# Attention with a layer norm beside a routed FFN: weighted values and row sums issued in groups of four units, exponentials issued per head, transposed maxima placed in another PSUM bank

**Profile.** How to read it: one execution, slowest core, us unless ns; L and a number is a source line. 1 busy time by engine, 2 the same in 40 slices (tenths; PEclk the granted TensorE clock), 3 DMA queues, 4 the chain that set the end, 5 groups by cost and what they waited for, 6 DMA issues and landing times.

```text
span 1184.4 us, 17869 instructions
## 1 busy us (share of the span) xinstructions
PE 1097.9 (93%) x5472; PEld 719.4 (61%) x5472; DVE 858.1 (72%) x1253; ACT 547.4 (46%) x779; POOL 749.0 (63%) x410
## 2 busy tenths in 40 slices
PE   1989998579999999999999999999999999999997
PEld 1878887345565656565656565746565666566553
DVE  7999992666776776768677867787677677766632
ACT  2534453025545454545454545454545454545553
POOL 5446461117776676667766766676758585758665
PEclk9989999679999999999999999999999999999998
DMA  5332221565444544454454535543645364535400
GB/s 191 125 123 108 89 90 42 136 146 132 95 96 105 143 112 95 105 136 111 94 133 107 120 85 134 114 113 85 147 111 120 85 142 104 116 84 115 110 19 18
DMA packets 86425, 128.37 MB, mean 108 GB/s; under 512 B 27497, under 2 KB 45418, under 8 KB 85870
## 3 DMA queue, kind: packets, MB, share of 16 engines
q1 hardware_dynamic: 86382, 127.85, 44.2%
HBM read 22.43 MB, written 16.78 MB: 33 GB/s over the span
## 4 chain that ended last, share of the span: by engine, by line
PE 73%; DVE 5%; issue 1%; SPq 1%; DMA 1%; POOL 1%; ACT 0%; DVEq 0%; POOLq 0%; ACTq 0%
PE a_bank_o L1214 20%; PE a_bank_s L1200 12%; PE a_bank_m L1175 10%; PE a_bank_s L1201 9%; PE a_bank_f L1111 8%; PE a_bank_f L1140 7%; PE a_bank_d L1225 5%; PE a_bank_f L1128 2%; DVE a_straight L968 1%; DVE a_mx L991 1%; DVE a_ks L983 1%; DMA a_swapped<-a_qs 1%; POOL a_psum L807 0%; DVE a_q L947 0%; ACT a_p L910 0%
## 5 line engine op out<-in xcount | busy, mean ns | idle before, releaser
L991 DVE TENSOR_REDUCE a_mx<-a_bank_m 128x2 f32<-128x1024 f32 x251 | 306.3, 1220 | 215.4 <-PE a_bank_m L1175 215.4
L910 ACT ACTIVATE a_p<-a_bank_s 128x1024 f32<-128x1024 f32 x256 | 262.7, 1026 | 357.4 <-PE a_bank_s L1201 342.1
L807 POOL TENSOR_TENSOR a_psum<-a_psum,a_p 128x1024 f32<-128x1024 f32 x128 | 308.8, 2413 | 24.1 <-ACT a_p L910 18.4
L803 POOL TENSOR_TENSOR a_psum<-a_p 128x1024 f32<-128x1024 f32 x64 | 157.3, 2458 | 250.6 <-PE a_bank_d L1225 132.5
L1214 PE MATMUL a_bank_o<-a_p,a_v 128*64 128x512 f32 x1024 | 253.7, 611 | 0.1
L1200 PE MATMUL a_bank_s<-a_q,a_k 68*128 68x512 f32 x512 | 219.5, 429 | 2.7 <-DVE a_mx L991 1.4
L1201 PE MATMUL a_bank_s<-a_q,a_k 128*128 128x512 f32 x512 | 204.0, 398 | 0.0
L1175 PE MATMUL a_bank_m<-a_k,a_q 66*128 66x512 f32 x502 | 166.6, 413 | 23.9 <-DVE a_mx L991 17.1
L1200 PEld LDWEIGHTS a_bank_s<-a_q,a_k 68*128 68x128 f32 x512 | 97.0, 189 | 135.2 <-issue 85.7
L1214 PEld LDWEIGHTS a_bank_o<-a_p,a_v 128*64 128x64 f32 x1024 | 64.1, 138 | 122.2 <-issue 119.1
L1175 PEld LDWEIGHTS a_bank_m<-a_k,a_q 66*128 66x128 f32 x502 | 90.8, 192 | 56.4 <-DVE a_mx L991 29.3
(11 more groups left out here) (159 smaller groups left out, 1678.8 us busy)
## 6 DMA issues: line engine op xcount, KB each, us to landing
a_q<-a_qs SPq DMA_DIRECT2D x128, 256.0 KB, 4.4
a_swapped<-a_qs SPq DMA_DIRECT2D x128, 128.0 KB, 2.3
a_q<-a_qs SPq DMA_DIRECT2D x128, 128.0 KB, 2.3
a_k<-a_ks SPq DMA_DIRECT2D x96, 128.0 KB, 4.0
kept_xT<-scratch_xt SPq DMA_DIRECT2D x8, 1024.0 KB, 5.0
x<-in_x SPq DMA_DIRECT2D x8, 512.0 KB, 5.4
scratch_xt<-xTh SPq DMA_DIRECT2D x8, 512.0 KB, 2.9
scratch_xt<-xTl SPq DMA_DIRECT2D x8, 512.0 KB, 3.6
```

The costliest lines, as they stand in the source:

```text
L803: pool.tensor_tensor(psum[:], p[:, 0], p[:, 1], ALU.add).then_inc(psum_done, 1)
L807: pool.tensor_tensor(psum[:], psum[:], p[:, kt], ALU.add).then_inc(psum_done, 1)
L910: act.activation(p[:, kt], bank_s[:], ACT.Exp).then_inc(exp_done, 1)
L991: dve.tensor_reduce(mx[:, parity, 2 * i:2 * i + 2], bank[:], axis=AX.X, op=ALU.max).then_inc(max_done, 1)
```

**Timings so far.**

| what | before |
|---|---|
| median of 3 runs | 1184.22 us (1183.1 to 1185.74) |
| the profiled execution's own time | 1186.23 us |
| its span in the trace | 1184.4 us |
| granted TensorE clock, mean over the span | 0.975 |
| busy: TensorE / VectorE / ScalarE / GpSimd | 1097.9 / 858.1 / 547.4 / 749.0 us |
| chain that ended last, TensorE's share | 73% |

**Computes.**

```python
# B, L, D = 8, 512, 256; H, KV, HD = 16, 4, 64; S = 512, F = 1024, all float32
def attention(x):                      # x is the layer norm of the input
    q, k, v = heads(x @ Wq), heads(x @ Wk), heads(x @ Wv)
    k, v = repeat(k, H // KV), repeat(v, H // KV)
    q = q * cos + rotate_half(q) * sin
    k = k * cos + rotate_half(k) * sin
    attn = einsum('bhqd,bhkd->bhqk', q, k) / sqrt(HD) + slopes * (key_pos - query_pos)
    out = einsum('bhqk,bhkd->bhqd', softmax(attn, axis=-1), v)
    return merge_heads(out) @ Wo

def ffn(h):                            # the half of the tokens with the top scores goes through the FFN
    top_scores, top_idx = top_k(h @ w_router, S // 2)
    y = gelu(h[top_idx] @ W1 + b1) @ W2 + b2
    return h.at[top_idx].add(sigmoid(top_scores) * y)

result = x + attention(layernorm(x)) + ffn(layernorm(x))
```

**Patch.** The weighted values of four units of a pair of heads are always issued together, at units 0 and 4 of a step, and their row sums right behind them; that gives 8 groups a batch. The exponentials of a unit are two instructions, one for each head of 128x512, each with a signal of its own, and the scores of each head wait for and signal that head's part alone. The transposed maxima go to `bank_o` in place of `bank_d`, and the transposition stands behind the unit's maxima matmuls rather than ahead of them.

```diff
--- before.py
+++ after.py
@@ -608,24 +608,6 @@
 
         return not (is_last(b) and g >= 2)
 
-    HELD = ((2, 3, 6, 7), (1, 2, 4, 5), (2, 3, 6, 7), (1, 2, 5))
-
-    def holds_values(b, g, u):
-
-        if u not in HELD[g]:
-            return False
-        if isinstance(b, int) and b == 0 and (g, u) in ((0, 6), (0, 7)):
-            return False
-        return not is_last(b) or (g, u) in ((0, 2), (0, 3), (0, 6), (0, 7), (1, 1), (2, 6), (2, 7), (3, 1))
-
-    def odd_sums(g):
-
-        return 1 if g % 2 == 0 else 0
-
-    def even_sums(g):
-
-        return 5 if g % 2 == 0 else 6
-
     CONSTANTS = 16 * 2
     stage = p[:].rearrange("p t h l -> p (t h l)")[:, 0:PAIRS * D]
...
@@ -661,7 +643,7 @@
 
             sp.wait_ge(q_hi, 2 * f + n + 1)
             if past(f, 4):
-                sp.wait_ge(score_mm, UNITS * (f - 3))
+                sp.wait_ge(score_mm, 2 * UNITS * (f - 3))
             for j in range(2):
                 sp.dma_start(q1[0:HD, g, 2 * n + j].bitcast(F32),
                              qs[j * HD:(j + 1) * HD, f % 2, n].bitcast(F32)).then_inc(q1_in[g][n], 16)
...
@@ -797,12 +779,12 @@
 
             n, kt, r = UNITS * s + u, u % TT, 2 * s + u // TT
             if kt == 1:
-                pool.wait_ge(exp_done, n + 1)
+                pool.wait_ge(exp_done, 2 * (n + 1))
                 if past(r, 1):
                     pool.wait_ge(den_mm, r)
                 pool.tensor_tensor(psum[:], p[:, 0], p[:, 1], ALU.add).then_inc(psum_done, 1)
             elif kt > 1:
-                pool.wait_ge(exp_done, n + 1)
+                pool.wait_ge(exp_done, 2 * (n + 1))
                 pool.wait_ge(psum_done, 3 * r + kt - 1)
                 pool.tensor_tensor(psum[:], psum[:], p[:, kt], ALU.add).then_inc(psum_done, 1)
 
@@ -901,13 +883,14 @@
                 before = (b, g - 1) if g else (b - 1, KV - 1)
                 for u in range(UNITS):
                     n, kt, r = UNITS * s + u, u % TT, 2 * s + u // TT
-                    act.wait_ge(score_mm, n + 1)
                     if past(b, 1) or n >= TT:
                         act.wait_ge(pv_mm, n - TT + 1)
                         act.wait_ge(psum_done, 3 * (r - 1) + max(kt, 1))
                     if isinstance(b, int) and b == 0 and n < 1:
                         act.wait_ge(w_lo, 1)
-                    act.activation(p[:, kt], bank_s[:], ACT.Exp).then_inc(exp_done, 1)
+                    for j in range(2):
+                        act.wait_ge(score_mm, 2 * n + j + 1)
+                        act.activation(p[:, kt, j], bank_s[:, j], ACT.Exp).then_inc(exp_done, 1)
                     if u == 0 and (past(b, 1) or g > 0):
                         output_raw(2 * s - 1)
                     if u == 1 and g == 2 and not is_last(b):
@@ -995,9 +978,9 @@
             dve.wait_ge(maxT_mm, f + 1)
             if past(f, 1):
                 dve.wait_ge(max_in, MAX_IN * f)
-            dve.tensor_scalar(nmh[:], bank_d[:, 0:P], -1.0, None, ALU.mult).then_inc(neg_hi, 1)
+            dve.tensor_scalar(nmh[:], bank_o[:, 0:P], -1.0, None, ALU.mult).then_inc(neg_hi, 1)
             dve.wait_ge(neg_hi, f + 1)
-            dve.scalar_tensor_tensor(out=nml[:], in0=bank_d[:, 0:P], scalar=-1.0, in1=nmh[:].bitcast(F32),
+            dve.scalar_tensor_tensor(out=nml[:], in0=bank_o[:, 0:P], scalar=-1.0, in1=nmh[:].bitcast(F32),
                                      op0=ALU.mult, op1=ALU.subtract).then_inc(neg_lo, 1)
 
         def normalize(r, half):
@@ -1178,11 +1161,10 @@
 
         def transpose_maxima(f, parity):
             pe.wait_ge(max_done, UNITS * (f + 1))
-            if past(f, 2):
-                pe.wait_ge(o_done, 2 * (f - 1))
             if past(f, 1):
+                pe.wait_ge(raw_done, 2 * f - 1)
                 pe.wait_ge(neg_lo, f)
-            pe.transpose(bank_d[:, 0:P], mx[:, parity], ident[:]).then_inc(maxT_mm, 1)
+            pe.transpose(bank_o[:, 0:P], mx[:, parity], ident[:]).then_inc(maxT_mm, 1)
 
         def scores(b, g, u):
 
@@ -1191,36 +1173,36 @@
                 pe.wait_ge(max_in, MAX_IN * (s + 1))
                 pe.wait_ge(k2_in[g], K2_IN * (b + 1))
                 pe.wait_ge(q2_in[g % 2], Q2_IN * (2 * b + g // 2 + 1))
-            if past(b, 1) or g > 0 or u > 0:
-                pe.wait_ge(exp_done, UNITS * s + u)
-            else:
+            if not (past(b, 1) or g > 0 or u > 0):
                 pe.wait_ge(max_done, UNITS + UNITS - AHEAD)
             for j in range(2):
+                if past(b, 1) or g > 0 or u > 0:
+                    pe.wait_ge(exp_done, 2 * (UNITS * s + u) + j - 1)
                 h = 2 * (u // TT) + j
                 pe.matmul(bank_s[:, j], k1[0:ROWS, g, kt * P:(kt + 1) * P], q1[0:ROWS, g, h], start=True, stop=False)
                 last = pe.matmul(bank_s[:, j], k2[:, g, kt * P:(kt + 1) * P], q2[:, g % 2, h], start=False, stop=True)
-            last.then_inc(score_mm, 1)
+                last.then_inc(score_mm, 1)
 
         def weighted_values(b, g, u):
 
             s = 4 * b + g
             kt, r = u % TT, 2 * s + u // TT
-            pe.wait_ge(exp_done, UNITS * s + u + 1)
+            pe.wait_ge(exp_done, 2 * (UNITS * s + u + 1))
             if u == 0:
                 pe.wait_ge(v_in[g], V_IN * (b + 1))
+            if u == TT:
+                pe.wait_ge(neg_lo, s + 1 if is_last(b) and g == KV - 1 else s + 2)
             if kt == 0 and past(r, 1):
                 pe.wait_ge(raw_done, r)
             for j in range(2):
                 last = pe.matmul(bank_o[j * HD:(j + 1) * HD], v[:, g, kt], p[:, kt, j], start=(kt == 0), stop=(kt == TT - 1))
             last.then_inc(pv_mm, 1)
 
-        def row_sums(r, transposed):
+        def row_sums(r):
 
             pe.wait_ge(psum_done, 3 * (r + 1))
             if past(r, 1):
                 pe.wait_ge(o_done, r)
-            if transposed is not None:
-                pe.wait_ge(neg_lo, transposed + 1)
             for j in range(2):
                 last = pe.matmul(bank_d[j * HD:(j + 1) * HD], ones[:], psum[:, j], start=True, stop=True)
             last.then_inc(den_mm, 1)
@@ -1289,16 +1271,15 @@
                     after_output(b, 0, 2 + n)
                 queries((g + 3) % KV, n)
 
-            done = -1
             for g in range(KV):
                 s = 4 * b + g
                 nxt = not is_last(b)
                 for u in range(UNITS):
                     scores(b, g, u)
+                    if (m := max_unit(b, g, u)):
+                        maxima(*m)
                     if u == 5 and not (is_last(b) and g == KV - 1):
                         transpose_maxima(s + 1, (g + 1) % 2)
-                    if (m := max_unit(b, g, u)):
-                        maxima(*m)
                     if g % 2 == 1 and u < 2:
                         output_part(g, u + 2)
                     if u in (2, 3) and g == 1 and nxt:
@@ -1317,27 +1298,19 @@
                         values(u - 5)
                     if u in (6, 7) and g % 2 == 0:
                         output_part(g, u - 6)
-                    if holds_values(b, g, u):
-                        continue
-                    if u == odd_sums(g) and g % 2 == 0 and (past(b, 1) or g > 0):
-                        row_sums(2 * s - 1, None)
-                    if u == even_sums(g) and g % 2 == 1:
-                        row_sums(2 * s, s + 1 if nxt or g < KV - 1 else None)
-                    upto = UNITS * g + u - (0 if (g, u) == (1, 3) and nxt else 1)
-                    for n in range(done, upto + 1):
-                        if n >= 0:
-                            weighted_values(b, n // UNITS, n % UNITS)
-                        elif past(b, 1):
-                            weighted_values(b - 1, KV - 1, UNITS - 1)
-                    done = upto + 1
-                    if u == odd_sums(g) and g % 2 == 1:
-                        row_sums(2 * s - 1, None)
-                    if u == even_sums(g) and g % 2 == 0:
-                        row_sums(2 * s, s + 1)
+                    if u == 0 and (past(b, 1) or g > 0):
+                        for n in range(TT, UNITS):
+                            weighted_values(b if g else b - 1, (g - 1) % KV, n)
+                        row_sums(2 * s - 1)
+                    if u == TT:
+                        for n in range(TT):
+                            weighted_values(b, g, n)
+                        row_sums(2 * s)
 
         batches(pe, body)
-        weighted_values(B - 1, KV - 1, UNITS - 1)
-        row_sums(2 * STEPS - 1, None)
+        for n in range(TT, UNITS):
+            weighted_values(B - 1, KV - 1, n)
+        row_sums(2 * STEPS - 1)
         last_output()
```

More of the change, by code:

```diff
@@ L697, in place_q2 @@
             if past(f, 2):
-                sp.wait_ge(score_mm, UNITS * (f - 1))
+                sp.wait_ge(score_mm, 2 * UNITS * (f - 1))
             heads = q2[:, slot].rearrange("p (n j) l -> p n j l", j=2)
```

**After the run.** Slower: a run takes 2.9% more time than it did.

| what | before | after |
|---|---|---|
| median | 1184.98 us (4 runs, 1183.1 to 1186.84) | 1218.54 us (4 runs, 1217.86 to 1220.43) |
| ratio to before | | 1.029, 95% interval 1.0269 to 1.0311: slower |
| span of the profiled execution | 1184.4 us | 1218.6 us |
| a batch in the middle, from one transposition of maxima to the fourth behind it | 115.8 us | 119.3 us |
| groups of weighted values and row sums in such a batch | 17 | 8 |

The last row adds up, over the 32 units of a batch, how far the maxima matmuls start behind the last matmul of the scores beyond the usual 0.235 us.

A forecast was written before the change was run, and what follows sets the result against it. TensorE was taken to set the time in the attention phase; 5.5 us a batch of waits less 1.8 for switches gave net 3.7, some 26 us slower over seven and a half batches: 1209 us, 8 in 10 between 1188 and 1226.

The forecast's parts named there:

- The bound: Attention phase: TensorE sets the time, standing still only 11.5 us between 300 and 1140 us, all for VectorE's maxima.
- The round of the maxima buffer: Seven units a batch with 1.4 us of work: round 1.93 us or more, at least 0.5 us lost in each.
- all waits on the maxima: TensorE waiting on the one buffer of the maxima: about 5.5 us a batch more, after setting off the existing wait.
- The slow sums: VectorE sums of 2.85 us between two reductions: among the operations making a bare stretch lose 1 to 2 us.
- The price of a switch: TensorE's queue around weighted values: about 0.2 us for each group; 17 groups become 8, saving 1.8 us a batch.
- The start: First attention steps: no term of their own; net 3.7 us a batch over seven and a half batches, some 26 us slower.
- The exponentials: Split exponentials: add ScalarE work with slack and shorten the scores' loop; no size given.

**Why the prediction was right, and where a term was mis-sized.**

**The main cause.** The change made the kernel 33.6 us slower (1184.98 to 1218.54 us) because it made TensorE wait for VectorE. TensorE's maxima matmuls (raw scores from which the maxima of the softmax are taken) have one buffer, and VectorE must reduce it before the next unit may write it. Before, a unit that had neither a projection nor an output part had weighted values to fill the reduction's time; grouped in fours, they left seven units of a batch with 1.4 us of work against a round of the buffer (write, reduction, next write) of 1.93 us, and more where VectorE does something else between two reductions. The waits ahead of the maxima matmuls rose from 2.0 to 7.5 us in a batch, and TensorE's idle time for VectorE's maxima between 300 and 1140 us from 11.5 to 39.7 us. With VectorE's reductions and rotation sums shortened and the negation of the transposed maxima out of the way, the grouped kernel took 1154.7 us, faster than the ungrouped one with the reduction shortened, which has no waits on the maxima (1162.1 us); so it is VectorE's queue, and not the groups, that makes the change slower. Shortening the reduction alone was not enough: the grouped kernel then took 1182.0 us, 20 us more than the ungrouped one, with 3.4 us of waits on the maxima left in a batch. The move of the transposed maxima to another bank was not tried by itself; from 300 to 1140 us the trace of the kernel after names no wait of TensorE for that bank.

**The bound was named rightly.** The prediction said that TensorE sets the time and that its waits are for VectorE's maxima. TensorE's busy time did not change (1097.9 and 1096.5 us), the span grew by 34.2.

**The round of the maxima buffer was right.** It forecast 1.93 us or more, and at least 0.5 us lost in each of seven units. The pitch of maxima was 1.93 to 1.95 us in three such units, with an idle VectorE, 0.50 to 0.52 us of wait. The other four lost more: 1.15 and 1.17 us where VectorE had the negation ahead of the reduction, 0.67 and 0.83 us where it had two products of the rotation of queries, 0.68 us each. For all waits on the maxima it forecast 5.5 us a batch more; 5.46 were measured (7.47 less 2.0), and the seven units by themselves make 5.3.

**The slow sums were on the list, but cost little that is new.** The prediction counted VectorE's sums of the rotation among what makes a stretch without filler lose 1 to 2 us. In the batch read, no unit without filler stood behind one. The longest wait of a batch, 1.65 us from start to start (1.48 of idle), did come where two sums stood between reductions, but in a unit that has a projection, and the kernel before waits at the same place for 1.65 us of idle, behind sums of 2.68 and 1.78 us. TensorE there, first before and then after:

```profile
674.99 0.73 PE L1175 MATMUL a_bank_m<-a_k,a_q 66*128 66x512 f32 x2 [1.65 <-DVE a_mx L991]
...
692.93 0.73 PE L1158 MATMUL a_bank_m<-a_k,a_q 66*128 66x512 f32 x2 [1.48 <-DVE a_mx L974]
```

New by slow sums are two waits of 0.2 and 0.3 us in units that have a projection. The two sums took 1.75 and 1.79 us in the kernel after; one took 0.68 us elsewhere in it. Timelines of VectorE and GpSimd:

```profile
688.27 1.75 DVE L951 TENSOR_TENSOR a_straight<-a_straight,a_swapped 128x512 f32<-128x512 f32 x1
689.95 1.79 DVE L966 TENSOR_TENSOR a_ks<-a_ks,a_vs 128x512 f32<-128x512 f32 x1
...
686.74 2.73 POOL L789 TENSOR_TENSOR a_psum<-a_psum,a_p 128x1024 f32<-128x1024 f32 x1
689.44 1.75 POOL L766 TENSOR_TENSOR a_qs<-a_straight,a_qs 128x512 fp32r<-128x512 f32 x1
```

The first sum ends at 690.02, 0.55 us behind GpSimd's addition (689.47), the second at 691.74, 0.55 us behind GpSimd's subtraction (691.19). It is so throughout: from 300 to 1100 us each of the 33 slow sums of the kernel before and of the 40 of the kernel after ends 0.55 to 0.56 us behind the end of a GpSimd operation, and none of the others, of 0.68 us, has such an end inside it. The Trainium skill, SBUF — State Buffer, section "SBUF: two separate sides", says that a VectorE operation with two SBUF inputs and a GpSimd operation that reads SBUF lock a shared pair of ports for the whole instruction; it also says that the operation that starts first gets the pair and the other is blocked. By that rule the loser waits it out, and these rows agree.

**The price of a switch was too small.** The prediction took 0.2 us for each group of weighted values, 1.8 us a batch. It read the delay into the group and the one between the first two matmuls of the scores behind it, 0.1 us each, and missed that the last matmuls of a group also take 0.1 us longer until the scores start. Added up from the starts of TensorE's instructions in one batch, these delays came to 5.8 us before and 3.0 after: 2.8 us for nine groups, 0.3 each. With no weighted values held back in the kernel before (31 groups in place of 17), a batch took 118.6 us, against 113.3 for the kernel before with the reduction over half the keys, which like it has no waits on the maxima to speak of: 0.38 us for each of 14 groups more. The Trainium skill, TensorEngine Tiling (Array Packing), section "Key Properties", says that changing the tiling mode drains the TensorE; the weighted values and row sums load weights of 64 columns and all others 128, and the delays on both sides of a group agree with that; their size is measured here.

**Costs were left out that nearly made up for it.** Behind a wait the next matmul starts 0.57 us after the maxima matmuls and not 0.46. And once a batch, behind a transposition, TensorE now also waits for VectorE's product of the rotation of queries before it may write the projections' bank:

```profile
732.18 0.63 PE L1158 MATMUL a_bank_m<-a_k,a_q 66*128 66x512 f32 x2
733.10 0.74 PE L1111 MATMUL a_bank_f<-kept_Wvh,kept_xT 128*128 128x256 f32 x4 [0.29 <-DVE a_qs L946]
```

The projection starts 0.92 us behind the maxima matmuls, 0.46 more than usual; with the transposition back ahead of the maxima this wait is gone. Added up in the same way, both come to 0.9 us a batch, so the restarts are some 0.4 of it. The sum of a batch in the middle is 5.5 for waits on the maxima and 0.9 for these two, less 2.8 for the switches: 3.6 us, and 3.55 was measured (119.34 less 115.79). The forecast was 3.7. That it came so near is luck: an error of 1.0 us (the switches) and one of 0.9 us (what was left out), with opposite signs.

**The start was mis-sized.** The prediction spread its 3.7 us evenly over seven and a half batches and gave 26 us for it; the product is 27.8, and its forecast of 1209 us is 25 us above the time before. The spans of the profiled executions differ by 34.2 us. Six batches in the middle gave 19.8 of it (six times 3.55 us, less 1.7 us because the granted clock fell twice there in the kernel before and once in the kernel after), what follows them 3.5, and the first five steps of the attention 10.9 where the pace of the middle would be 4.4. There the granted clock stayed at its lower level for longer. Stretches of TensorE, first of the kernel before, then of the kernel after (us, busy us, granted clock, DMA share, GB/s):

```profile
260.00:280.00 20.00, 20.00 (x75) 0.88 0.62 145
280.00:300.00 20.00, 19.19 (x78) 1.00 0.61 132
300.00:320.00 20.00, 20.00 (x84) 1.00 0.48 107
```

```profile
260.00:280.00 20.00, 19.59 (x67) 0.78 0.62 146
280.00:300.00 20.00, 18.53 (x63) 0.83 0.54 120
300.00:320.00 20.00, 19.18 (x74) 0.92 0.36 79
```

A granted clock of 0.83 over 20 us is a mix of 2.4 and 1.2 GHz that does the work of 16.6 us. Over the three stretches the kernel after lost 9.4 us of full speed (4.4, 3.4 and 1.6), the one before 2.4: 7 us, which is about the excess of the start (10.9 less 4.4). The other runs fit. The grouped and the ungrouped kernel, both with the reduction over half the keys, were within 2 us of each other after five steps, and their mean granted clock from 240 to 380 us was 0.94 in both. The three grouped kernels with whole reductions had 0.88 or 0.89 there, all five others 0.94 or 0.95. So the low clock goes with the waits; that they cause it is argued from this, not shown by a run of its own.

**The exponentials** got no number in the prediction, only that the split shortens the scores' loop. It does more: with whole exponentials the grouped kernel took 1249.3 us, 31 us more; in the profiled executions, which differ by 27 us, a lower granted clock (0.962 against 0.970) makes about 11 of it.

**What to carry to other kernels.**

A filler that looks movable on one engine can be what hides another engine's round trip. Before regrouping, write down for each single-buffered bank the round from write to reader to write again, add what else stands in the reader's queue there, and compare it with the least work that the writer will have between two writes, not with the average. Here nine saved switches of 0.3 us were worth 2.8 us a batch, and seven units left without filler cost nearly all of 5.5 us of waits, with 0.9 more for restarts and a wait on a second bank.

**What was not expected of the hardware.**

- One wait can be paid twice. In the grouped kernel with the short reduction TensorE stood still for 1.46 us, and then sixteen matmuls of weighted values took 5.35 us in place of 3.65. Its stretches (us, busy us of TensorE, weight loads, VectorE, ScalarE and GpSimd, granted clock, DMA share, GB/s):

```profile
655.00:669.00 14.00, 12.50 (x52) 7.19 (x48) 10.21 (x11) 8.02 (x15) 9.22 (x5) 1.00 0.72 167
669.00:673.00 4.00, 4.00 (x13) 1.23 (x14) 3.16 (x5) 1.60 (x3) 4.00 (x4) 0.57 0.11 23
673.00:690.00 17.00, 16.51 (x93) 10.59 (x89) 7.54 (x14) 6.88 (x13) 10.32 (x6) 1.00 0.60 132
```

  The granted clock was at its full level until 669 us and mostly at 1.2 GHz in the 4 us behind. It fell at this place in three of six middle batches of that kernel, and in all six with the transposition moved back, where it took away what the shorter waits had given (a batch of 119.5 us with the fall in it). The kernel before waits there for 1.65 us in every batch and the kernel after for 1.48, and the clock fell in two of six batches before and in one after. With whole exponentials it fell in four. Of these 16 falls 15 began less than 2 us behind a wait of 1.45 us or more, and one behind two waits of 0.64 and 0.75 us in a row. The three kernels whose TensorE never waits over 0.6 us in these batches (the short reduction or nothing held back in the ungrouped kernel, VectorE relieved in the grouped one) had none. So the fall goes with such a wait, but did not follow each of them.
